# Grouped convolution of a linear-attention layer: from three fp32r passes on the full array to plain float32 on 32x32 tiles

## What was changed

The convolution multiplies float32 values as they are, with no split. The planes are regrouped: partition group g (32 partitions, 8 channels times 4 planes) holds the planes of one parity of patch row and column halves, and a slot holds four pairs. The band matrix falls into 32x32 blocks, of which those that are zero for a shift are left out: a row group keeps 9 of its 16 pairs of a shift and a block. Row group r, column tile c and pair k are tied by k = oc ^ c with oc = r ^ d, so each of the four turns d lets every row group write another bank at any column tile; between turns TensorE waits for the matmuls of the turn before. All four banks are read by ScalarE (two) and VectorE (two) before the next slot starts. The transposes are placed between turns and behind slots; the products for vk use 32-column tiles, and ones in the transposed v give the sum of k. The grid is loaded into six buffers, one for each slot of a head, and q of the convolution goes to a tensor of its own, which the last phase loads with two transfers beside the one of q.

```diff
 phase2_agg
-    RING = 3                       # 24 slots of one pair per head
+    OCT = 4; G = 32
+    SLOTS = PARTS * NPAIR // OCT   # 6 slots of four pairs per head
-        ps_c = [m.ps(f"ps_conv{i}") for i in range(RING)]
+        ps_c = [m.ps(f"ps_conv{k}") for k in range(OCT)]
...
 TensorE
-                def conv(h, s):
-                    pe.wait_ge(s_gl, h * SLOTS + s + 1 + 2 * RING)
-                    pe.wait_ge(s_ev, h * SLOTS + s + 1)
-                    for a in range(2):
-                        for b in range(2):
-                            ws = [v[jj][:, 2 * a + b].rearrange("p o y x -> p (o y x)") for v in (bh, bl)]
-                            xs = [v[s % RING][:, :, a:a + NB, b:b + NB] for v in (gh, gl)]
-                            for w, mv in split_passes(ws[0], ws[1], xs[0], xs[1]):
-                                last = nc.tensor.matmul(ps_c[s % RING][:], w, mv, start=(k == 0), stop=(k == 11))
-                    last.then_inc(s_conv, 1)
+                def steps(d, r):
+                    oc = r ^ d
+                    for a in range(2) if d < 2 else (oc // 2,):
+                        for b in range(2) if d % 2 == 0 else (oc % 2,):
+                            yield oc, a, b
+
+                def turn(h, s, d):
+                    jj = s // 2
+                    n = len(list(steps(d, 0)))
+                    todo = [list(steps(d, r)) for r in range(4)]
+                    for i in range(n):
+                        for r in range(4):
+                            oc, a, b = todo[r][i]
+                            w = band[jj][r * G:(r + 1) * G, 2 * a + b, oc].rearrange("p o y x -> p (o y x)")
+                            for c in range(4):
+                                k = oc ^ c
+                                one = nc.tensor.matmul(ps_c[k][c * G:(c + 1) * G, :], w,
+                                                       xin[s][r * G:(r + 1) * G, k, :, a:a + NB, b:b + NB],
+                                                       start=(d == 0 and i == 0), stop=(d == 3))
+                                if d == 3:
+                                    one.then_inc(s_c[k], 1)
+                                elif i == n - 1:
+                                    one.then_inc(s_turn, 1)
...
+                        pe.wait_ge(s_in[s], h * (16 * 4) + 16 * 4)
+                        pe.wait_ge(s_ea, h * (2 * SLOTS) + 2 * s + 2)
+                        pe.wait_ge(s_ed, h * (2 * SLOTS) + 2 * s + 2)
+                        for d in range(4):
+                            if d > 0:
+                                place(h, s, d, first)
+                                pe.wait_ge(s_turn, (h * SLOTS + s) * 48 + 16 * d)
+                            pe.sem_inc(s_begun, 1)
+                            turn(h, s, d)
+                        place(h, s, 4, first)
...
 where the transposes (16 per head) and the products (4 per head) go, by slot and turn
+            return {(1, 1): (0,), (1, 4): (1, 2), (2, 1): (3,), (2, 2): (4,), (2, 4): (5, 6), (3, 1): (7,),
+                    (3, 4): (8, 9), (4, 1): (10,), (4, 4): (11, 12), (5, 1): (13,), (5, 4): (14, 15)}.get((s, place), ())
+            return {(0, 1): (-1, 2), (0, 4): (-1, 3), (4, 4): (0, 0), (5, 4): (0, 1)}.get((s, place))
...
 products for vk
-                            nc.tensor.matmul(out, kth[:, pair, 2 * b + t], v.rearrange("p l n -> p (l n)"), ...)
-                            last = nc.tensor.matmul(out[:, P:], ktl[:, pair, 2 * b + t], v[:, 1], ...)
+                                for c in range(4):
+                                    last = nc.tensor.matmul(ps_vk[c * G:(c + 1) * G, at:at + G + 1],
+                                                            kT[pair][:, 2 * b + t, c * G:(c + 1) * G],
+                                                            vT[pair][:, 2 * b + t, c], start=(t == 0), stop=(t == 1))
...
 SyncE
-                    sp.dma_start(xin[c % RING][:]..., src.rearrange("b i (k n) -> (i k) b n", n=GRID))
+                    for g in range(4):
+                        src = grid_d[part * 2 * OCT:(part + 1) * 2 * OCT, PART[jj], g, bass.ds(h * DIM, DIM)]
+                        sp.dma_start(xin[s][g * G:(g + 1) * G]..., src.rearrange("b i (s n) -> (i s) b n", s=4))
...
 VectorE (ScalarE the same for k = 0, 1)
+                def read_conv(h, s, k):
+                    pair = (s % 2) * OCT + k
+                    dve.wait_ge(s_c[k], h * (4 * SLOTS) + 4 * s + 4 + 4 * SLOTS)
+                    if s < 2:
+                        dve.wait_ge(s_t, h * (2 * NPAIR) + NPAIR + pair + 1)
+                        nc.vector.tensor_scalar_max(kvf[pair][:], ps_c[k][:], 0.0).then_inc(s_ed, 1)
...
 GpSimd: no splits; it sets the ones of vT once
 phase 1: the store of the grid goes in four runs per partition, by group
 phase 3
-                    sp.dma_start(qraw(c), src).then_inc(s_q[c], 16)
+                    sp.dma_start(qraw(c)[:, 0:KT], src).then_inc(s_q[c], 16)
+                    for t in range(KT):
+                        sp.dma_start(qraw(c)[:, KT + t], src[:, at, :, yo % 2]).then_inc(s_q[c], 16)
```

More of the change, by code:

```diff
@@ L218, in _ @@
                     pattern=[[-DIM, HT]], channel_multiplier=1).then_inc(s_mask, 1)
[L220 to L224, removed]
+                pool.wait_ge(s_mask, 4)
                 sel(out=keep["headmask"][:], in_=keep["headmask"][:], compare_op=ALU.is_ge, fill=0.0,
                     base=DIM - 1, pattern=[[DIM, HT]], channel_multiplier=-1).then_inc(s_mask, 1)
[L228 to L233, removed]
+                pool.wait_ge(s_mask, 5)
                 nc.gpsimd.memset(spread_f[:], 0.0).then_inc(s_sp, 1)
@@ L343, in stores @@
                         staged_wait(sp, b, t * NBK + NBK - 1)
-                        row = (j * KT + half) * P
-                        sp.dma_start(grid_d[b, row:row + P, :],
-                                     stage[j][:].rearrange("p a b c -> p (a b c)")).then_inc(s_st[j], 16)
+                        dst = grid_d[b, j, :, half * P:(half + 1) * P]
+                        sp.dma_start(dst.rearrange("g p n -> p g n"),
+                                     stage[j][:].rearrange("p (g s) b c -> p g (s b c)", g=4)).then_inc(s_st[j], 16)
                         if j == 0:
@@ L603, in kept, with phase2_agg @@
     }
-def phase2_agg(nc, keep, kern_d, grid_d, q_d, n_batch, n_heads):
+def phase2_agg(nc, keep, kern_d, grid_d, q2_d, n_batch, n_heads):
     NPAIR = n_batch // 2
[L612 to L615, removed]
-    RING = 3
+    OCT = 4
+    G = 32
+    SLOTS = PARTS * NPAIR // OCT
     PART = (1, 2, 0)
-    assert n_batch % CH == 0 and SLOTS % RING == 0 and CHUNKS % RING == 0
+    assert NPAIR == 2 * OCT
     with ExitStack() as ctx:
         m = Mem(nc, ctx)
-        xin = [m.sb(f"grid_in{i}", [P, CH, GS, GS]) for i in range(RING)]
-        gh = [m.sb(f"grid_hi{i}", [P, 2, GS, GS], F32R) for i in range(RING)]
-        gl = [m.sb(f"grid_lo{i}", [P, 2, GS, GS], F32R) for i in range(RING)]
+        xin = [m.sb(f"grid_in{s}", [P, OCT, 2, GS, GS]) for s in range(SLOTS)]
@@ L624, in phase2_agg @@
         win = [m.sb(f"window{jj}", [P, KROW]) for jj in range(PARTS)]
[L625 to L631, removed]
@@ L632, in phase2_agg @@
-        vk_m = m.sb("vkb_m", [P, 2, 2, DIM, 2 * NPL])
-        ps_c = [m.ps(f"ps_conv{i}") for i in range(RING)]
+        band = [m.sb(f"band{jj}", [P, 4, 4, DIM, 2, 2]) for jj in range(PARTS)]
+        kvf = [m.sb(f"kv_agg{p}", [P, BANK]) for p in range(NPAIR)]
+        qf = [m.sb(f"q_agg{i}", [P, OCT, BANK]) for i in range(2)]
+        kT = [m.sb(f"kt_agg{p}", [P, 4, P]) for p in range(NPAIR)]
+        vT = [m.sb(f"vt_agg{p}", [P, 4, 4, G + 1]) for p in range(NPAIR)]
+        vk_m = [m.sb(f"vkb_m{i}", [P, 4, DIM, 4]) for i in range(2)]
@@ L634, in phase2_agg @@
+        ps_c = [m.ps(f"ps_conv{k}") for k in range(OCT)]
         ps_t = [m.ps(f"ps_tr{i}") for i in range(2)]
[L635 to L638, removed]
+        ps_vk = m.ps("ps_vkb")
+        s_one = m.sem("ones_set")
+        s_in = [m.sem(f"grid_in{s}_loaded") for s in range(SLOTS)]
         s_win = [m.sem(f"window{jj}_loaded") for jj in range(PARTS)]
-        s_bhi = m.sem("bands_hi_made")
@@ L641, in phase2_agg @@
         s_band = m.sem("bands_made")
[L642 to L646, removed]
+        s_turn = m.sem("conv_turn_done")
+        s_begun = m.sem("conv_turn_begun")
+        s_free = m.sem("grid_in_freed")
+        s_c = [m.sem(f"conv{k}_made") for k in range(OCT)]
+        s_ea = m.sem("conv01_read")
+        s_ed = m.sem("conv23_read")
+        s_t = m.sem("pair_transposed")
@@ L647, in phase2_agg @@
+        s_tr = [m.sem("even_pair_read"), m.sem("odd_pair_read")]
         s_vk = m.sem("vkb_made")
+        s_m = m.sem("vkb_masked")
         s_g = m.sem("vkb_read")
-        s_ks = m.sem("ksum_made")
         s_qst = [m.sem(f"q_agg{i}_stored") for i in range(2)]
         def load_window(eng, h, jj):
[L655 to L659, removed]
@@ L661, in quadrants @@
```

(238 more changed lines are left out.)

133 lines of the change are left out of this document (43 added, 90 removed).

## The program it belongs to

```python
qkv = einsum('bchw,oc->bohw', x, w_qkv)
dw  = conv(qkv, w_dw, 5x5, padding 2, one filter per channel)
agg = einsum('bgihw,goi->bgohw', dw.reshape(B, 96, 8, H, W), w_pw.reshape(96, 8, 8))
qkv_ms = concatenate([qkv, agg])          # 64 heads of 24 channels
q, k, v = relu(t[:, :, :8]), relu(t[:, :, 8:16]), t[:, :, 16:] with a row of ones
vk  = einsum('bhen,bhdn->bhed', v, k)
out = einsum('bhed,bhdn->bhen', vk, q);  out = out[:-1] / (out[-1:] + 1e-15)
y   = batch_norm(einsum('bchw,oc->bohw', out, w_proj));  return x + y
```

## Baseline

| | before |
|---|---|
| time, median of 3 runs | 5517.12 us |
| the profiled execution: time, span | 5515.23 us, 5513.5 us |
| TensorE busy, of the span | 5308.2 us (96%), 27988 matmul records |
| VectorE, ScalarE, GpSimd busy | 3090.8 (56%), 2073.4 (38%), 2236.9 us (41%) |
| granted TensorE clock, mean | 0.993 |
| convolution matmuls, first and last start | 1727.0 and 4455.6 us |
| DMA | 975.19 MB, mean 177 GB/s |

### Its profile

How to read it: one execution, slowest core, us unless ns; L and a number is a source line. 1 busy time by engine, 2 the same in 40 slices (tenths; PEclk the granted TensorE clock), 3 DMA queues, 4 the chain that set the end, 5 groups by cost and what they waited for, 6 DMA issues and landing times. The chain is left out here.

```text
span 5513.5 us, 91121 instructions
## 1 busy us (share of the span) xinstructions
PE 5308.2 (96%) x27988; PEld 4246.5 (77%) x27988; DVE 3090.8 (56%) x5653; ACT 2073.4 (38%) x3718; POOL 2236.9 (41%) x1832
## 2 busy tenths in 40 slices
PE   7999999999998999999999999999999989999998
PEld 5887888888887787887887878878888766666666
DVE  5554544544545444454454544544445468888887
ACT  4445544544542222222222222222222235545454
POOL 2212212211312444444444444444444436666666
PEclk9999999999999999999999999999999999999999
DMA  5545555555543444434434344344443456776764
GB/s 227 224 201 218 224 213 213 216 226 213 212 201 138 132 124 120 133 116 129 128 114 134 121 127 128 115 131 126 122 129 118 123 197 256 267 273 259 276 259 191
DMA packets 390192, 975.19 MB, mean 177 GB/s; under 512 B 20288, under 2 KB 283296, under 8 KB 361376
## 3 DMA queue, kind: packets, MB, share of 16 engines
q1 hardware_dynamic: 318720, 905.93, 45.6%
q10 hardware_dynamic: 71424, 68.66, 3.9%
HBM read 542.94 MB, written 431.58 MB: 177 GB/s over the span
## 5 line engine op out<-in xcount | busy, mean ns | idle before, releaser
L711 POOL TENSOR_TENSOR grid_lo<-grid_in,grid_hi 128x578 fp32r<-128x578 f32 x768 | 1021.5, 1330 | 1496.7 <-DVE grid_hi L746 1496.7
L895 PE MATMUL ps_conv<-grid_hi,band_hi 128*128 128x512 f32 x3072 | 1294.0, 421 | 17.9 <-POOL grid_lo L711 17.9
L895 PE MATMUL ps_conv<-grid_lo,band_hi 128*128 128x512 f32 x3072 | 1259.2, 410 | 0.0
L895 PE MATMUL ps_conv<-grid_hi,band_lo 128*128 128x512 f32 x3072 | 1253.7, 408 | 0.0
L423 POOL TENSOR_TENSOR xl<-xraw,xh 128x1024 fp32r<-128x1024 f32 x120 | 346.7, 2948 | 1219.6 <-ACT xh L374 1219.6
L832 ACT ACTIVATE kv_agg<-ps_conv 128x512 f32<-128x512 f32 x512 | 306.7, 599 | 1315.5 <-PE ps_conv L895 1315.5
L895 PEld LDWEIGHTS ps_conv<-grid_lo,band_hi 128*128 128x128 f32 x3072 | 582.3, 190 | 171.5
L895 PEld LDWEIGHTS ps_conv<-grid_hi,band_hi 128*128 128x128 f32 x3072 | 583.2, 190 | 159.3 <-issue 18.0
L895 PEld LDWEIGHTS ps_conv<-grid_hi,band_lo 128*128 128x128 f32 x3072 | 585.7, 191 | 143.3
L531 PE MATMUL ps_qkv<-xh,wq_hi 128*128 128x512 f32 x1536 | 613.5, 399 | 81.8 <-ACT stage_v L389 61.7
L531 PE MATMUL ps_qkv<-xl,wq_hi 128*128 128x512 f32 x1536 | 603.6, 393 | 0.0
(11 more groups left out here) (122 smaller groups left out, 9300.0 us busy)
## 6 DMA issues: line engine op xcount, KB each, us to landing
grid_in<-grid SPq DMA_DIRECT2D x384, 578.0 KB, 4.0
q_raw<-relu_q SPq DMA_DIRECT2D x80, 1024.0 KB, 9.4
grid<-stage_q SPq DMA_DIRECT2D x32, 2312.0 KB, 6.9
grid<-stage_k SPq DMA_DIRECT2D x32, 2312.0 KB, 6.9
grid<-stage_v SPq DMA_DIRECT2D x32, 2312.0 KB, 7.0
xraw<-in_x SPq DMA_DIRECT2D x32, 2048.0 KB, 10.5
relu_q<-qbuf SPq DMA_DIRECT2D x32, 2048.0 KB, 11.1
relu_q<-q_agg ACTq DMA_DIRECT2D x256, 256.0 KB, 2.4
```

The source lines that it names most:

```text
L711: nc.gpsimd.tensor_tensor(gl[s % RING][:].rearrange("p b y x -> p (b y x)"), xin[c % RING][:, 2 * half:2 * half + 2].rearrange("p b y x -> ...
L895: last = nc.tensor.matmul(ps_c[s % RING][:], w, mv, start=(k == 0), stop=(k == 11))
```

## Timing with the edit

Slower: a run takes 10.5% more time than it did.

The changed kernel takes 6097.83 us, the median of 4 runs (6089.76 to 6111.17), against 5518.03 us before (4 runs): a ratio of 1.1053, 95% interval 1.1032 to 1.1073. It is 10.5% slower. The convolution matmuls, which started from 1727.0 to 4455.6 us before, now start from 1735.8 to 5024.4 us, and the last ends at 5025.0: the phase is some 560 us longer, and the rest of the kernel some 20 us. With 192 slots of four pairs that is 17.1 us per slot, where the same work took 14.2 us and 12.0 us was forecast.

A forecast was written before the change was run, and what follows sets the result against it. TensorE alone was taken to bound the convolution phase: 7.7 us columns, waits, and 0.5 us transposes made 12.0 us per slot, 2304 us over 192 slots, some 5095 us; with a little for tile issue 5130 us, range 4850 to 5950.

The forecast's parts named there:

- the sum of 12.0 us per slot: Convolution phase on TensorE: columns, waits and transposes per four image pairs, 12.0 us where it was 14.2; 2304 us over 192 slots.
- columns, 18 passes of 0.43: Convolution matmuls: if 16 tiles overlap, each has 9 float32 matmuls, 18 passes of 512 columns, 7.7 us per slot.
- drains, waits between turns, reads of the banks: Newly exposed waits: three drains between turns, some 0.6 us each; at a slot's end a drain and two evictions, about 2.0 us.
- transposes and products: Convolution slots: transposes of 0.60 us per four pairs lie half in the waiting gaps; 0.5 us is added per slot.
- The strongest way to slower: Convolution's instruction supply: at 60 ns per load-and-matmul pair, 288 pairs take 17.3 us, kernel near 6850 us; slower overall 0.32.
- the 424 us that were forecast: Saving in the convolution phase: 192 slots at 12.0 us take 2304 us, 424 us less than before.

## Afterwards

### Why the prediction was wrong

The forecast was 5130 us, faster; the kernel took 6097.83 us, slower and outside the range of 4850 to 5950. The step that failed is the sum of 12.0 us per slot: it puts TensorE's supply with instructions at nothing. That supply is the main cause of the loss. The loop over heads, six slots with their transposes and products, no longer stays on the core: the run fetches 9.73 MB of instructions where it fetched 0.41 MB before, and TensorE stops inside turns and at the jump back to the loop's start, and then runs for a while at the lower clock. Shown on the chip: with transposes, products and band copies left out, the kernel took 6012.77 us; the same convolutions with two slots in the loop instead of six took 5450.79 us and fetched 0.57 MB. That is 562 us, 2.9 us per slot, about as much as the whole loss of 580 us. The changed kernel's own trace gives nearly the same: 353.2 us at "issue", of which 342.5 us are gaps that each ended 1.2 to 2.1 us after an instruction packet had landed, and 391 us at the lower clock, of which half, some 195 us, is lost by estimate; 549 us together. The two parts weigh otherwise in the runs without transposes, where the clock is the larger one.

In the sum, by slot of four pairs (last column: the first three lines are read from an undisturbed slot of the run with two slots in the loop, the next two are differences between runs; that run's slots averaged 13.8 us, 0.2 more than its three lines give):

| term, us per slot | forecast | measured |
|---|---|---|
| columns, 18 passes of 0.43 | 7.7 | 7.7 |
| the weights of further steps | none | 1.4 |
| drains, waits between turns, reads of the banks | 3.8 | 4.5 |
| transposes and products | 0.5 | 0.6 |
| instructions not there, and the clock that they cost | none | 2.9 |
| sum | 12.0 | 17.1 |

Point by point:

- That TensorE alone bounds the phase, and that what VectorE, ScalarE and GpSimd lose saves nothing by itself, held. GpSimd went from 2236.9 to 1029.4 us busy, and the kernel became slower.
- That sixteen tiles of 32x32 run side by side, as four column tiles and four row tiles do in the last phase of the kernel before, held: in an undisturbed turn of one step, 32 records of 512 columns, two passes on each tile, take 1.16 us with the drain.
- That each further step (the next 32 records of a turn) then follows at 0.86 us failed. It takes 1.10 to 1.18 us, five times per slot, because the weights of the next step are loaded only when the passes before are over. With half the columns in each matmul a step at the same clock took 0.76 us, so some 0.33 us of it are not column time. The Trainium skill, page "TensorE: Matmul & The Clock Gate", section "Part 3: Packing small matmuls — row/col tiling", says that a weight load overlaps a running matmul only where the row group differs. The second step's loads look like that, but the first step's do not: all 32, for both passes and all row groups, were done in 0.27 us, while the first pass was still streaming. What holds the later ones back is open.
- The waits were estimated nearly right: three gaps of 0.43 to 0.50 us and one of 1.9 us, and 0.3 us of stagger and drain in each turn, 4.5 us against 3.8.
- The strongest way to slower was named as supply, but by the wrong mechanism, and given too little weight. The forecast took 60 ns between pairs of a weight load and a matmul, the closest spacing in its rows, and a kernel of 6850 us. That spacing was more likely set by columns than by supply: the first of the two matmuls has 130 columns, and at the pace of the convolution before, 512 columns in 0.25 us, 130 take 0.06 us (an estimate). Undisturbed, a further step's 32 pairs take 1.10 to 1.18 us, 34 to 37 ns each. What the forecast left out is where the instructions come from, though the count of instructions in a pass of the loop could be had from the program. A float32 matmul is two pairs, so 144 of them make 576 instructions per slot and 3456 per head, ahead of transposes and products, where the loop before had about 900.

The Trainium skill, page "Runtime: NRT & Kernel Launch", section "Instruction fetch mechanics", says that TensorE holds 128 KiB of instructions, 2048, refilled in blocks of 16 KiB, 256 instructions, that crossing a block is mostly hidden, and that a taken branch out of the fetched window stalls the engine. Its sizes fit these runs: packets of 16 KiB, a loop of about 1200 instructions had 14 packets in the whole phase, by 256 instructions to a packet about one fetch for each of its three parts, and one of more than 3456 had 571, about 18 for every head (estimates). The 6.7 us at the jump back fit its branch. That crossing a block is hidden does not fit: 128 stalls, 147 us, fell inside turns, where no branch stands. No run tried a loop between these two sizes, so where the fetching starts is not shown.

With the supply cured, the change would still not have brought the 424 us that were forecast. Taking 2.9 us from the 17.1 us of a slot leaves 14.2 us, what the kernel before needed. This is an estimate, since no complete kernel with a short loop was run. What then stands against the forecast is above all the 1.4 us for the weights of further steps.

### What to carry to other kernels

Before a matmul is cut into small tiles, count the instructions of one pass of the loop that it stands in, and look at the instruction queue's bytes: if they are near the program's size times the number of passes, the loop is being fetched again, and a short loop over the same work can be worth more than the tiles. When an engine idles at "issue" in the middle of a chain of its own, with no semaphore wait between the records, suspect that it waits for its program, as TensorE did here, and see whether instruction packets land just before it goes on. Take the cost of a tiled matmul from several steps in a row, since the first has its weights loaded ahead and the next ones may not.

### What the runs showed of the hardware

- The instruction packets took a median of 1.2 us each, and the convolution fetched one every 5.8 us on average (571 in 3289 us); the stalls came all the same, for example 3.0 us inside a turn and 6.7 us at the end of a head. No two of the 571 packets overlapped, and the next one started 2.0 us or more after the one before had landed. Why the fetch does not run further ahead is not settled.
- Taking 1488 window transfers away did not help the fetches (with transposes and products left out, 5969.36 us with them and 6012.77 us without).
- With full columns and two slots in the loop the clock was granted at 0.99 from 1800 to 4300 us, and with half the columns, at the same waits between turns, at 0.56, most of the time at its lower level of 1.2 GHz. A step then took as long as one with all columns at 2.4 GHz: the last turn 1.17 us against 1.16. Halving the columns saved only 108 us of 5450.79.
